# State space: TensorE's program written out for eight batches; ternary MLP: one stream of products over all batches

## The chip, the cores and the metric

The kernel runs on one core of one Trainium2 chip. The metric is the device time of one execution in microseconds. Its engines are TensorE (PE in the profile; PEld is its weight load), VectorE (DVE), ScalarE (ACT), GpSimd (POOL) and SyncE (SP, which here issues the DMAs). Each engine works through its own instruction stream in order and waits on semaphores that the others raise.

## The reference

Eight sublayers run one after the other on `x` of shape (8, 512, 256), each as `x = x + layernorm(f(layernorm(x)))`. The change touches the second and the third.

```python
# second sublayer: ternary MLP, FF = 1024
def _ternary(w):
    scale = jnp.maximum(jnp.mean(jnp.abs(w)), 1e-08)
    w_t = jnp.clip(jnp.round(w / scale), -1.0, 1.0)
    return w + jax.lax.stop_gradient(w_t - w)
h = jnp.einsum('bsd,fd->bsf', x, _ternary(W1)) + b1
h = jax.nn.gelu(h, approximate=False)
out = jnp.einsum('bsf,df->bsd', h, _ternary(W2)) + b2

# third sublayer: state space, 8 heads, state 64
proj = x @ W_in.T                     # x_inner, z, and B, C, dt of each head
x_conv = silu(causal_conv4(x_inner) + conv_b)
dt = softplus(dt_proj + dt_bias);  dA = exp(-exp(A_log) * dt);  dB = B_proj * dt
h_t = dA_t * h_{t-1} + dB_t x_t;  y_t = C_t h_t + D * x_t
out = (y * silu(z)) @ W_out.T
```

## The kernel before

All of `x` stays on the chip: 8 batches (NB) of 512 rows, each batch as four tiles of 128 rows. A sublayer is a function that gives each engine its own program; the programs meet through semaphores that count up. The helper `each_batch` (L60) writes a program as a hardware loop over the first seven batches and one body for the last. In a loop a wait's value is computed in a register from the batch number; in a body written out it is a constant. `NormIn` (L68) and `NormOut` (L142) are the layer norms before and after the function: statistics on DVE (four `bn_stats`, four `bn_aggr`, one add), the inverse square root on POOL (`pow`, L125 and L200), normalise on DVE (L120, L191), and, for the output, four adds into `x` on POOL (L207). DVE does the input norm of batch i+1 and the output norm of batch i-1 while batch i is multiplied.

**Ternary MLP** (`gelu_mlp`, L743). The weights are made ternary once. Per batch, PE turns the normed rows (8 transposes, L132), ACT rounds them to fp32r as `x_hi` (L904) and DVE makes the rest `x_lo` (`rest_of_x`, L822). FF is cut into eight parts f. `first_product(i, f)` (L929) is four products of 512 columns into one of four PSUM banks `psH[f % 4]`; ACT applies the gelu into a ring of four tiles (L912) and casts to `h_hi` (L915); DVE makes `h_lo` (`rest_of_h`, L827). `second_product(i, f)` (L938) waits for `h_lo` of f and is eight products of 256 columns that accumulate over f in the two banks `psO`. When all eight parts are in, DVE copies `psO` with the bias to `o` (`take_output`, L834), and only then may second product 0 of the next batch overwrite the banks (semaphore `o_taken`).

PE's order of one batch (L944) is first products 0 to 7 with second product f-3 behind first product f, the transposes of the next batch after first product 6, and second products 5, 6, 7 at the end; `x_ready` of the next batch is waited for behind them. DVE's order (L840) is take_output(i-1), rest_of_h 0 and 1, input statistics(i+1), rest_of_h 2, input normalise(i+1), rest_of_h 3, output statistics(i-1), rest_of_h 4, output normalise(i-1), rest_of_h 5 to 7, rest_of_x(i+1). DVE and POOL run body 0, a loop over batches 1 to 6, and body 7. ACT and PE run `each_batch`.

**State space** (`state_space`, L1120). The recurrence is done in chunks. Within a chunk it is a tree of LEVELS = 6 levels. At each level PE multiplies blocks of B and C (L1605, 128 products of 32 columns for both pairs k of heads), DVE copies the result to its place (L1302) and scales C (L1284 and L1291), and POOL scales B (L1415); the next level waits for all of these. Between the levels PE has other products: 512-column rows of W_in (L1544), head weights (L1670), transposes (L1684, L1554). After the sixth level come the transposes of B (L1614), more rows of W_in, the chunk states (L1627), the spread of step sizes (L1588, with filler products L1579), the products within chunks (L1642) and between them (L1658), rows of W_in for the next batch, and W_out (L1716). PE's body (L1662) is run by `each_batch` at L1732. DVE and POOL have body 0, a loop over 1 to 6 and body 7; ACT has `each_batch`.

Of the kernel before, what the change touches and what calls it, by code (L numbers as in the profile page):

```python
# [12 lines left out]
NB = 8  # L13
# [46 lines left out]
def each_batch(eng, body, ahead=1):  # L60

    with eng.Fori(0, NB - ahead) as i:
        body(i, True)
    for i in range(NB - ahead, NB):
        body(i, False)
# [674 lines left out]
FT = FF // P  # L740


def gelu_mlp(nc, g, tag, w):  # L743
# [5 lines left out]
    with ExitStack() as ctx:  # L749
        s = Common(nc, ctx, g.sems)  # L750
        a, z = g.open(s, tag)
        HB = 4
        AHEAD = 3
        x_hi = s.sb(tag + "x_hi", [P, EC, T], F32R)
        x_lo = s.sb(tag + "x_lo", [P, EC, T], F32R)
        RING = 4
# [20 lines left out]
        w_ready = s.sem(tag + "w_ready")  # L777
# [3 lines left out]
        act_ready = s.sem(tag + "act_ready")  # L781
        h_hi_ready = s.sem(tag + "h_hi_ready")
        h_ready = s.sem(tag + "h_ready")
        o_psum = s.sem(tag + "o_psum")
        o_taken = s.sem(tag + "o_taken")
        block = ctx.enter_context(nc.Block())

        @block.vector
        def _(eng):
            ve = nc.vector  # L790

            def limits(m):

                eng.wait_ge(sum_ready, m + 1)
                ve.tensor_scalar(half[:, m:m + 1], psO[m][:, 0:1], 1.0 / (E * FF), 1e-8, ALU.mult,
                                 ALU.max).then_inc(limit, 1)
                eng.wait_ge(limit, 5 * m + 1)
                ve.tensor_scalar(minus_half[:, m:m + 1], half[:, m:m + 1], -0.5, None, ALU.mult).then_inc(limit, 1)
                eng.wait_ge(limit, 5 * m + 2)
                ve.tensor_scalar(half[:, m:m + 1], minus_half[:, m:m + 1], -1.0, None, ALU.mult).then_inc(limit, 1)  # L800
                eng.wait_ge(limit, 5 * m + 3)

            def halves(v, m, j):

                if m:
                    return v.rearrange("p (a n) -> p a n", a=2)[:, j, :]
                return v.rearrange("p (c n) -> p c n", c=EC)[:, :, j * (FF // 2):(j + 1) * (FF // 2)]

            def make_ternary(m, j):
                if m:  # L810
                    eng.wait_ge(w_ready, 2)
                v = halves(raw[m], m, j)
                ve.tensor_scalar(halves(below[:, :], m, j), v, minus_half[:, m:m + 1], None,
                                 ALU.is_lt).then_inc(limit, 1)
                eng.wait_ge(limit, 5 * m + 4 + j)
                ve.scalar_tensor_tensor(halves(tern[m][:, :], m, j), v, half[:, m:m + 1], halves(below[:, :], m, j),
                                        ALU.is_gt, ALU.subtract).then_inc(w_ready, 1)

            def rest_of_x(n):
                for c in range(EC):  # L820
                    eng.wait_ge(x_hi_ready, n * EC + c + 1)
                    ve.tensor_tensor(x_lo[:, c, :], a.psT[c][:, :], x_hi[:, c, :].bitcast(F32),  # L822
                                     ALU.subtract).then_inc(x_ready, 1)

            def rest_of_h(i, f):
                eng.wait_ge(h_hi_ready, i * FT + f + 1)
                ve.tensor_tensor(h_lo[:, f, :], h_act[:, f % RING, :], h_hi[:, f, :].bitcast(F32),  # L827
                                 ALU.subtract).then_inc(h_ready, 1)

            def take_output(i):  # L830
                eng.wait_ge(o_psum, i + 1)
                z.free(eng, i)
                for j in range(2):
                    ve.tensor_tensor(o[:, 2 * j:2 * j + 2, :], psO[j][:, :], w["b2"], ALU.add).then_inc(o_taken, 1)  # L834
                eng.wait_ge(o_taken, i * 2 + 4)

            def source(t):
                return o[:, t, :]

            def body(i, before, more):  # L840

                if before:
                    take_output(i - 1)
                rest_of_h(i, 0)
                rest_of_h(i, 1)
                if more:
                    a.statistics(eng, i + 1)
                rest_of_h(i, 2)
                if more:
                    a.normalise(eng, i + 1)  # L850
                rest_of_h(i, 3)
                if before:
                    z.statistics(eng, i - 1, source, o_psum, 0)
                rest_of_h(i, 4)
                if before:
                    z.normalise(eng, i - 1, source)
                for f in range(5, FT):
                    rest_of_h(i, f)
                if more:
                    rest_of_x(i + 1)  # L860

            ve.memset(ones[:, :], 1.0).then_inc(ones_ready, 1)
            ve.memset(h_act[:, :, 0:1], 0.0).then_inc(h_ready, RING)
            ve.memset(o[:, 0, 0:1], 0.0).then_inc(o_taken, 2)
            g.begin_vector(eng)
            eng.wait_ge(g.weights[w["sem"]], w["count"])
            limits(0)
            rest_of_x(0)
            make_ternary(0, 0)
            make_ternary(0, 1)  # L870
            limits(1)
            make_ternary(1, 0)
            make_ternary(1, 1)
            g.settle_vector(eng)
            body(0, False, True)
            with eng.Fori(1, NB - 1) as i:
                body(i, True, True)
            body(NB - 1, True, False)
            g.ahead_vector(eng)
            take_output(NB - 1)  # L880
            g.end_vector(eng, source, o_psum, 0)
# [41 lines left out]
        @block.tensor  # L923
        def _(eng):
            def first_product(i, f):

                for c in range(EC):
                    for k, part in enumerate((x_hi, x_lo)):
                        mm = nc.tensor.matmul(psH[f % HB][:, :], W1[:, c, f * P:(f + 1) * P], part[:, c, :],  # L929
                                              start=c == 0 and k == 0, stop=c == EC - 1 and k == 1)  # L930
                mm.then_inc(h_psum, 1)

            def second_product(i, f):
                eng.wait_ge(h_ready, i * FT + f + 1 + RING)
                for t in range(TT):
                    for part in (h_hi, h_lo):

                        mm = nc.tensor.matmul(psO[t // 2][:, (t % 2) * E:(t % 2 + 1) * E],  # L938
                                              part[:, f, t * P:(t + 1) * P], W2[:, f, :],
                                              start=f == 0 and t % 2 == 0 and part is h_hi, stop=f == FT - 1,  # L940
                                              skip_group_check=True)
                return mm

            def body(i, more):  # L944
                eng.wait_ge(x_ready, i * EC + EC)
                for f in range(FT + AHEAD):
                    if f == FT // 2:
                        eng.wait_ge(w_ready, 2)
                    if f < FT:
                        first_product(i, f)  # L950
                    if f == FT - 2 and more:
                        a.tensor(eng, i + 1)
                    if f == AHEAD:
                        eng.wait_ge(w_ready, 4)
                        eng.wait_ge(o_taken, i * 2 + 2)
                    if f >= AHEAD:
                        mm = second_product(i, f - AHEAD)
                mm.then_inc(o_psum, 1)

            a.tensor(eng, 0)  # L960
            eng.wait_ge(ones_ready, 1)
            for m in range(2):
                eng.wait_ge(abs_ready, m + 1)
                nc.tensor.matmul(psO[m][:, 0:1], ones[:, :], abs_sum[:, m:m + 1], start=True,
                                 stop=True).then_inc(sum_ready, 1)
            eng.wait_ge(w_ready, 1)
            each_batch(eng, body)


def spiking_mlp(nc, g, tag, w):  # L970

    with ExitStack() as ctx:
# [3 lines left out]
        HB = 4  # L976
        AHEAD = 2
        h = s.sb(tag + "h", [P, FT, T])
# [99 lines left out]
        def _(eng):  # L1078
# [16 lines left out]
            def body(i, more):  # L1095
                eng.wait_ge(a.ready, i * EC + EC)
                for f in range(FT + AHEAD):
                    if f < FT:
# [21 lines left out]
def state_space(nc, g, tag, w):  # L1120
# [11 lines left out]
    with ExitStack() as ctx:  # L1132
        s = Common(nc, ctx, g.sems)
        a, z = g.open(s, tag, in_place=True)
# [397 lines left out]
        def _(eng):  # L1532
# [7 lines left out]
            def rows(at, use, cols):  # L1540

                ps = bank(at, use)
                for c in range(EC):
                    mm = te.matmul(ps[:, :], w["W_in"][:, c, cols:cols + P], xnT[:, c, 1:T + 1],  # L1544
                                   start=c == 0, stop=c == EC - 1)
                mm.then_inc(filled, 1)
# [182 lines left out]
                rows(front(0, X + j), X + j, j * P)  # L1729
            for p in range(NPAIR):  # L1730
                rows(front(0, C + p), C + p, 1536 + p * P)
            each_batch(eng, body)  # L1732


def rwkv_mix(nc, g, tag, w):
# [1215 lines left out]
```

## Time and profile before

| | us |
|---|---|
| median of 3 runs | 2417.66 |
| lowest, highest | 2412.66, 2419.92 |
| profiled execution, own time | 2424.52 |
| profiled execution, span | 2422.8 |
| mean granted TensorE clock (share of full) | 0.955 |

| engine | busy us | share of span |
|---|---|---|
| PE | 2175.1 | 90% |
| DVE | 1713.9 | 71% |
| ACT | 1058.9 | 44% |
| POOL | 963.8 | 40% |

The span runs from the first to the last instruction of the profiled execution; the shares are means over all eight sublayers. The MLP's products lie between 247.8 and 416.8 us of the span, the state space's PE program between about 421 and 1100 us. A row of a timeline gives the start, the duration, the engine, the line, the operation with output <- inputs, how many were merged, and in brackets the idle time of that engine before it with the operation that ended it. "issue" stands where the profile shows nothing that was waited for. Queue rows (PEldq) are instructions that the sequencer handles alone.

### The profile page before, as it was taken

To read this page: it belongs to the slowest core of one execution; us is meant where nothing else is said; L and a number is where in the kernel's file an instruction comes from. 1 tells how busy PE (TensorE), PEld (TensorE's weight loads), DVE (VectorE), ACT (ScalarE), POOL (GpSimd) and SP (SyncE) were. 2 spreads that over 40 slices of the span, in tenths; PEclk is the share of its full clock that TensorE was granted. 3 is DMA by queue.
4 is the path that set the end of the run, shared out by engine and by line. 5 is a ranking of instruction groups with operands and counts; after the bars stand their busy time and mean duration, and the time that the engine had idled before them with its cause. 6 is when DMAs were issued, how large, how long until landed. Compare 5 with 4: busy or idle time off the path is not lost. (4 is left out here: it accounts for less than half of the span.)

```text
span 2422.8 us, 55155 instructions
## 1 busy us (share of the span) xinstructions
PE 2175.1 (90%) x20916; PEld 1484.1 (61%) x20916; DVE 1713.9 (71%) x3765; ACT 1058.9 (44%) x1655; POOL 963.8 (40%) x846
## 2 busy tenths in 40 slices
PE   6999887899999999988889999969899999989995
PEld 4777777466656666666644544546566767666663
DVE  3765777577977787777868878769755555546887
ACT  3443655344344334424456666655333333333331
POOL 0121223455645564572312223233566555550111
PEclk9998889899999999999989999989999999999998
DMA  4000100000000000000000000010100000000000
GB/s 133 1 0 2 50 0 8 6 2 3 3 2 2 2 3 2 2 3 22 8 6 1 0 0 0 1 39 1 35 1 0 0 0 0 0 0 9 17 17 26
DMA packets 21602, 24.88 MB, mean 10 GB/s; under 512 B 3648, under 2 KB 20032, under 8 KB 21184
## 3 DMA queue, kind: packets, MB, share of 16 engines
q1 hardware_dynamic: 21440, 22.50, 2.9%
q8 instruction: 129, 2.11, 0.4%
q14 instruction: 33, 0.27, 0.0%
HBM read 18.30 MB, written 4.19 MB: 9 GB/s over the span
## 5 line engine op out<-in xcount | busy, mean ns | idle before, releaser
L2038 DVE TENSOR_SCALAR l_wts<-l_psS,l_k_norm 128x384 f32<-128x384 f32 (+3 forms) x512 | 242.9, 543 | 73.2 <-PE l_psS L2291 72.7
L200 POOL TENSOR_TENSOR out_rs<-out_ve,minus_half 128x4 f32<-128x4 f32 x64 | 70.3, 1098 | 479.4 <-DVE out_ve L185 479.3
L1544 PE MATMUL l_psT<-l_xnT,arena 128*128 128x512 f32 x512 | 240.3, 618 | 0.0
L2546 POOL TENSOR_TENSOR l_kv_lo<-l_kv,l_kv_hi 128x1024 fp32r<-128x1024 f32 x64 | 152.0, 2380 | 119.8 <-ACT l_kv_hi L2596 119.8
L125 POOL TENSOR_TENSOR in_rs<-in_ve,minus_half 128x4 f32<-128x4 f32 x64 | 73.7, 1151 | 264.8 <-DVE in_ve L112 264.7
L2180 ACT ACTIVATE l_wts<-l_wts,l_decay 128x1280 f32<-128x1280 f32 x128 | 166.2, 1359 | 6.7 <-DVE l_wts L2038 6.7
L1544 PEld LDWEIGHTS l_psT<-l_xnT,arena 128*128 128x128 f32 x512 | 98.2, 199 | 110.8 <-issue 100.1
L2104 POOL TENSOR_SCALAR_AFFINE_SELECT l_wts<-l_wts 128x512 f32<-128x512 f32 (+1 forms) x96 | 73.1, 792 | 185.0 <-ACT l_wts L2180 185.0
L207 POOL TENSOR_TENSOR x<-x,l_out_y 128x256 f32 (+1 forms) x172 | 129.4, 781 | 29.5 <-DVE l_out_y L191 29.5
L1605 PEld LDWEIGHTS l_psL<-l_Ct,l_Bt 64*64 64x64 f32 x6144 | 101.7, 136 | 53.2 <-issue 49.1
L2596 ACT CAST l_kv_hi<-l_kv 128x1024 fp32r<-128x1024 f32 x64 | 67.0, 1047 | 148.3 <-DVE l_kv L2469 147.9
L1605 PE MATMUL l_psL<-l_Ct,l_Bt 64*64 64x32 f32 x6144 | 109.4, 222 | 21.5 <-issue 7.8
L120 DVE TENSOR_SCALAR xn<-x,in_mv,in_rs 128x256 f32 (+1 forms) x224 | 101.1, 514 | 37.6 <-POOL in_rs L125 37.1
L1415 POOL TENSOR_TENSOR l_Bt<-l_Bt,l_tot 128x512 f32<-128x512 f32 x80 | 115.1, 1457 | 20.4 <-PE l_psL L1605 19.7
L1083 PE MATMUL l_psH<-l_xnT,arena 128*128 128x512 f32 x256 | 117.9, 592 | 1.2 <-ACT l_xnT L139 1.2
L2288 PE MATMUL l_psS<-l_q,l_kz 32*128 32x512 f32 (+3 forms) x1024 | 98.0, 474 | 23.2 <-DVE l_wts L2038 23.2
L1091 PE MATMUL l_psO<-arena,l_h 128*128 128x256 f32 x512 | 118.3, 379 | 0.0
L2692 PE MATMUL l_psC<-arena,l_headsT 128*128 128x256 f32 x512 | 116.2, 380 | 0.0
L1091 PEld LDWEIGHTS l_psO<-arena,l_h 128*128 128x128 f32 x512 | 96.5, 190 | 30.6 <-issue 19.8
L191 DVE TENSOR_SCALAR l_out_y<-o,out_mv,out_rs 128x256 f32<-128x256 f32 x172 | 88.9, 579 | 31.2 <-POOL out_rs L200 31.1
L2692 PEld LDWEIGHTS l_psC<-arena,l_headsT 128*128 128x128 f32 x512 | 94.9, 190 | 11.6
L180 DVE BATCH_NORM_STATS2 out_st<-o 128x6 f32<-128x256 f32 x256 | 89.5, 411 | 16.0 <-PEq L2402 13.0
(313 smaller groups left out, 5366.4 us busy)
## 6 DMA issues: line engine op xcount, KB each, us to landing
x<-x_dram SPq DMA_DIRECT2D x8, 512.0 KB, 7.8
arena<-l_W_dram SPq DMA_DIRECT2D x4, 1024.0 KB, 9.2
out_dram<-x SPq DMA_DIRECT2D x8, 512.0 KB, 2.9
arena<-l_W_in_dram SPq DMA_DIRECT2D x1, 2056.0 KB, 7.7
arena<-l_W_V_dram SPq DMA_DIRECT2D x1, 1024.0 KB, 5.8
arena<-l_W_O_dram SPq DMA_DIRECT2D x1, 1024.0 KB, 7.6
arena<-l_Wq_dram SPq DMA_DIRECT2D x2, 256.0 KB, 3.6
arena<-l_Wk_dram SPq DMA_DIRECT2D x2, 256.0 KB, 3.8
```

Source lines behind the costliest of these rows:

```text
L120: ve.tensor_scalar(self.xn[:, t:t + 1, :], self.x_tile(n, t), self.mv[:, t, 0:1], self.rs[:, t:t + 1], ALU.subtract, ALU.mult).then_inc(se ...
L207: self.nc.gpsimd.tensor_tensor(xt, xt, self.y[:, t:t + 1, :], ALU.add).then_inc(self.added, 1)
L1083: mm = nc.tensor.matmul(psH[f % HB][:, :], W1[:, c, f * P:(f + 1) * P], xnT[:, c, 1:T + 1], start=c == 0, stop=c == EC - 1)
L1091: mm = nc.tensor.matmul(half_bank(t), h[:, f, t * P:(t + 1) * P], W2[:, f, :], start=f == 0 and t % 2 == 0, stop=f == FT - 1, skip_group_c ...
L1415: gp.tensor_tensor(b, b, t[:, :, :, 1:2].to_broadcast([P, 2, T // (2 * m), m]), ALU.mult).then_inc(b_ready, 1)
L1544: mm = te.matmul(ps[:, :], w["W_in"][:, c, cols:cols + P], xnT[:, c, 1:T + 1], start=c == 0, stop=c == EC - 1)
L1605: mm = te.matmul(psL[2 * k + b][hf * DS:(hf + 1) * DS, at:at + 32], Bt[r, p, t:t + DS], late, start=True, stop=True, skip_group_check=True)
L2038: ins = ve.tensor_scalar(wts[:, f, 4 * par + k, cols(t)], psS[n % RING][:, T_COL[t][0] - first:T_COL[t][0] - first + T_COL[t][1]], k_norm[ ...
L2180: sc.activation(v, v, ACT.Exp, scale=decay[:, h:h + 1]).then_inc(exp_ready, 1)
L2288: mm = te.matmul(ps, lhs[slot, f, t * P:(t + 1) * P], q[slot, f, 0:n], start=t == REGIONS[j][0], stop=False, skip_group_check=True)
L2546: nc.gpsimd.tensor_tensor(kv_lo[t % 3][:, half, :, :], kv[n % 2][:, :, :], kv_hi[t % 3][:, half, :, :].bitcast(F32), ALU.subtract).then_in ...
L2692: mm = nc.tensor.matmul(psC[t][:, 0:E], headsT[:, t % 2, k, :], W_O[:, k, :], start=k == 0, stop=k == 7)
```

## The change

Two edits. In the state space, PE's `each_batch(eng, body)` becomes a Python loop that writes the body eight times, with constants; the other engines' programs stay as they are.

In the ternary MLP the order of PE and of DVE changes, with no product, copy or norm added or taken away. On PE, second products 6 and 7 of a batch are issued in the next batch, behind its first products 0 and 1, and the last raises `o_psum`; then come first products 2 and 3, the wait for `o_taken`, second product 0, first 4, second 1, first 5, the transposes of the next batch, second 2, first 6, first 7 (with a wait on `act_ready`, so that ACT has read the bank it overwrites), and second products 3, 4, 5. PE runs body 0, a loop over 1 to 6, body 7, and the last two second products. On DVE the input statistics of batch i+1 move to the head of the body, take_output(i-1) moves behind rest_of_h 1, and rest_of_x(i+1) moves ahead of rest_of_h 7. ACT and POOL are unchanged.

```diff
--- before.py
+++ after.py
@@ -750,7 +750,6 @@
         s = Common(nc, ctx, g.sems)
         a, z = g.open(s, tag)
         HB = 4
-        AHEAD = 3
         x_hi = s.sb(tag + "x_hi", [P, EC, T], F32R)
         x_lo = s.sb(tag + "x_lo", [P, EC, T], F32R)
         RING = 4
@@ -838,13 +837,12 @@
                 return o[:, t, :]
 
             def body(i, before, more):
-
-                if before:
-                    take_output(i - 1)
+                if more:
+                    a.statistics(eng, i + 1)
                 rest_of_h(i, 0)
                 rest_of_h(i, 1)
-                if more:
-                    a.statistics(eng, i + 1)
+                if before:
+                    take_output(i - 1)
                 rest_of_h(i, 2)
                 if more:
                     a.normalise(eng, i + 1)
@@ -854,10 +852,11 @@
                 rest_of_h(i, 4)
                 if before:
                     z.normalise(eng, i - 1, source)
-                for f in range(5, FT):
+                for f in range(5, FT - 1):
                     rest_of_h(i, f)
                 if more:
                     rest_of_x(i + 1)
+                rest_of_h(i, FT - 1)
 
             ve.memset(ones[:, :], 1.0).then_inc(ones_ready, 1)
             ve.memset(h_act[:, :, 0:1], 0.0).then_inc(h_ready, RING)
@@ -941,21 +940,32 @@
                                               skip_group_check=True)
                 return mm
 
-            def body(i, more):
+            def body(i, before, more):
                 eng.wait_ge(x_ready, i * EC + EC)
-                for f in range(FT + AHEAD):
-                    if f == FT // 2:
-                        eng.wait_ge(w_ready, 2)
-                    if f < FT:
-                        first_product(i, f)
-                    if f == FT - 2 and more:
-                        a.tensor(eng, i + 1)
-                    if f == AHEAD:
-                        eng.wait_ge(w_ready, 4)
-                        eng.wait_ge(o_taken, i * 2 + 2)
-                    if f >= AHEAD:
-                        mm = second_product(i, f - AHEAD)
-                mm.then_inc(o_psum, 1)
+                first_product(i, 0)
+                if before:
+                    second_product(i - 1, FT - 2)
+                first_product(i, 1)
+                if before:
+                    second_product(i - 1, FT - 1).then_inc(o_psum, 1)
+                first_product(i, 2)
+                first_product(i, 3)
+                eng.wait_ge(o_taken, i * 2 + 2)
+                eng.wait_ge(w_ready, 3)
+                second_product(i, 0)
+                eng.wait_ge(w_ready, 2)
+                first_product(i, 4)
+                second_product(i, 1)
+                first_product(i, 5)
+                if more:
+                    a.tensor(eng, i + 1)
+                second_product(i, 2)
+                first_product(i, 6)
+                eng.wait_ge(act_ready, i * FT + FT - HB)
+                first_product(i, 7)
+                eng.wait_ge(w_ready, 4)
+                for f in range(3, FT - 2):
+                    second_product(i, f)
 
             a.tensor(eng, 0)
             eng.wait_ge(ones_ready, 1)
@@ -964,7 +974,12 @@
                 nc.tensor.matmul(psO[m][:, 0:1], ones[:, :], abs_sum[:, m:m + 1], start=True,
                                  stop=True).then_inc(sum_ready, 1)
             eng.wait_ge(w_ready, 1)
-            each_batch(eng, body)
+            body(0, False, True)
+            with eng.Fori(1, NB - 1) as i:
+                body(i, True, True)
+            body(NB - 1, True, False)
+            second_product(NB - 1, FT - 2)
+            second_product(NB - 1, FT - 1).then_inc(o_psum, 1)
 
 
 def spiking_mlp(nc, g, tag, w):
@@ -1729,7 +1744,8 @@
                 rows(front(0, X + j), X + j, j * P)
             for p in range(NPAIR):
                 rows(front(0, C + p), C + p, 1536 + p * P)
-            each_batch(eng, body)
+            for i in range(NB):
+                body(i, i < NB - 1)
 
 
 def rwkv_mix(nc, g, tag, w):
```

## Rows read from the trace of the kernel before

**Rows 1.** The page, section 1: busy time, share of the span, instructions.

```profile
PE 2175.1 (90%) x20916; PEld 1484.1 (61%) x20916; DVE 1713.9 (71%) x3765; ACT 1058.9 (44%) x1655; POOL 963.8 (40%) x846
```

**Rows 2.** Busy by windows (PE, PEld, DVE, ACT, POOL; clock): an MLP batch, a state-space batch.

```profile
315.15:335.95 20.80, 17.79 (x106) 15.84 (x105) 15.71 (x38) 12.33 (x19) 6.14 (x6) 0.92 0.00 0
...
627.70:709.60 81.90, 77.00 (x1304) 50.40 (x1303) 65.30 (x116) 32.68 (x53) 45.44 (x35) 0.98 0.01 2
```

**Rows 3.** Timeline of PE, MLP: start, us, line, operands, [idle <- releaser].

```profile
300.47 0.40 PE L929 MATMUL l_psH<-l_x_hi,l_tern 128*128 128x512 f32 x1
...
301.40 0.28 PE L938 MATMUL l_psO<-l_tern,l_h_hi 128*128 128x256 f32 x1
...
302.34 0.40 PE L929 MATMUL l_psH<-l_x_hi,l_tern 128*128 128x512 f32 x1
...
304.06 0.36 PE L938 MATMUL l_psO<-l_tern,l_h_hi 128*128 128x256 f32 x1
...
310.39 0.55 PE L938 MATMUL l_psO<-l_tern,l_h_hi 128*128 128x256 f32 x1 [3.01 <-DVE l_h_lo L827]
```

**Rows 4.** Timeline of DVE, MLP, one batch.

```profile
315.18 1.29 DVE L834 TENSOR_TENSOR o<-l_psO,arena 128x512 f32<-128x512 f32 x2 [1.91 <-PE l_psO L938]
...
319.23 1.40 DVE L107 BATCH_NORM_STATS2 in_st<-x 128x6 f32 x4
...
321.04 0.69 DVE L827 TENSOR_TENSOR l_h_lo<-l_h_act,l_h_hi 128x512 fp32r<-128x512 f32 x1
322.65 1.38 DVE L120 TENSOR_SCALAR xn<-x,in_mv,in_rs 128x256 f32 x4 [0.91 <-POOL in_rs L125]
...
324.55 1.40 DVE L180 BATCH_NORM_STATS2 out_st<-o 128x6 f32<-128x256 f32 x4
...
327.96 2.21 DVE L191 TENSOR_SCALAR l_out_y<-o,out_mv,out_rs 128x256 f32<-128x256 f32 x4 [0.90 <-POOL out_rs L200]
330.08 2.94 DVE L827 TENSOR_TENSOR l_h_lo<-l_h_act,l_h_hi 128x512 fp32r<-128x512 f32 x3
332.95 1.28 DVE L822 TENSOR_TENSOR l_x_lo<-l_psT,l_x_hi 128x512 fp32r<-128x512 f32 x2
```

**Rows 5.** Timeline of ACT, MLP.

```profile
316.00 0.69 ACT L912 ACTIVATE l_h_act<-l_psH,arena 128x512 f32<-128x512 f32 x1 [6.08 <-PE l_psH L929]
316.72 0.62 ACT L915 CAST l_h_hi<-l_h_act 128x512 fp32r<-128x512 f32 x1
317.24 0.68 ACT L912 ACTIVATE l_h_act<-l_psH,arena 128x512 f32<-128x512 f32 x1
```

**Rows 6.** Timeline of POOL, MLP.

```profile
328.56 3.31 POOL L207 TENSOR_TENSOR x<-x,l_out_y 128x256 f32 x4 [0.64 <-DVE l_out_y L191]
```

**Rows 7.** Line 62 (the loop), state space; ns min/median/max, first and last start.

```profile
L62 PEldq COMPARE_BRANCH  x7: 83/3533/3736, 546.0 to 1037.4; - x7
```

**Rows 8.** Timeline of PE, state space: a loop pass, then the last body.

```profile
631.71 1.83 PE L1605 MATMUL l_psL<-l_Ct,l_Bt 64*64 64x32 f32 x111
634.66 0.47 PE L1605 MATMUL l_psL<-l_Ct,l_Bt 64*64 64x32 f32 x17 [1.12 <-issue]
...
653.90 2.22 PE L1605 MATMUL l_psL<-l_Ct,l_Bt 64*64 64x32 f32 x128 [1.14 <-POOL l_Bt L1415]
...
678.33 0.50 PE L1627 MATMUL l_psL<-l_xt,l_x_pad 64*64 64x64 f32 x10 [0.44 <-issue]
...
1041.24 2.12 PE L1605 MATMUL l_psL<-l_Ct,l_Bt 64*64 64x32 f32 x128
...
1068.77 0.54 PE L1605 MATMUL l_psL<-l_Ct,l_Bt 64*64 64x32 f32 x21 [1.17 <-issue]
```

**Rows 9.** DMA queue of instructions, one state-space batch: packets, MB, share.

```profile
q8 instruction: 12, 0.20, 1.1%
```

**Rows 10.** Timeline of DVE, state space, first level of a pass.

```profile
633.00 2.00 DVE L1291 TENSOR_TENSOR l_Ct<-l_Ct,l_dA 128x512 f32<-128x512 f32 x1 [0.59 <-PE l_psL L1605]
```

More of the change, by code:

```diff
@@ L840, in body @@
             def body(i, before, more):
+                if more:
+                    a.statistics(eng, i + 1)
+                rest_of_h(i, 0)
+                rest_of_h(i, 1)
                 if before:
                     take_output(i - 1)
-                rest_of_h(i, 0)
-                rest_of_h(i, 1)
-                if more:
-                    a.statistics(eng, i + 1)
                 rest_of_h(i, 2)
```

## The prediction

> **What bounds the kernel now.** I read the page first: TensorE (PE) is busy 90% of the span [rows 1]. That is a mean over eight sublayers, so I then took busy time by windows, one batch of each stage that the change touches [rows 2]. One batch of the ternary MLP takes 20.80 us: PE is busy 17.79, VectorE (DVE) 15.71, ScalarE (ACT) 12.33, GpSimd (POOL) 6.14, at a granted clock of 0.92. One batch of the state-space sublayer takes 81.90 us with PE busy 77.00. Then the timeline of PE in each stretch, for what it waits on, and the timelines of the other engines for what the new order will meet.
>
> In the MLP the batch boundary is the cost. A first product starts 0.93 us before the second product behind it, a second product takes 0.94 to the next, and the eight transposes 0.79 (302.34 + 0.93 to 304.06) [rows 3]. Eight of each and the transposes make 7.44 + 7.52 + 0.79 = 15.8 us of work at full clock. The rest of the 20.80 is 3.01 us idle before second product 5, until h_lo is there, and about 1.5 us because the products after that pause run at the lower of the two clock levels, plus small restarts [rows 2, 3]. Nothing of the next batch fills it: all of batch i's second products stand ahead of first product 0 of batch i+1, whose input is ready long before. ACT idles 6.08 us for the same reason [rows 5].
>
> **The MLP, part by part.** No arithmetic is added or removed; 64 first and 64 second products remain. Second products 6 and 7 of batch i-1 move behind first products 0 and 1 of batch i. So the 3 us wait goes, and what is late next has to be found. PE alone would allow a period of 15.8 us, ACT 12.3. DVE has 15.7 busy and its queue is in order, so its waits are added. Its pieces, from start to start [rows 4]: take_output 1.29, input statistics 1.81 (319.23 to 321.04), one rest_of_h 0.6, input normalise 1.3, output statistics 1.81, output normalise 2.13, three rest_of_h beside POOL's adds 2.87 (so 1.13 for each of two, 0.6 for the third), rest_of_x 1.2. The adds last 3.31 us [rows 6].
>
> I put them in the new order, with time 0 at the end of rest_of_x, where first product 0 may start. PE: first product 0 at 0, second 6 at 0.9, first 1 at 1.9, second 7 at 2.8 to 3.9, first 2, first 3, end 5.6. ACT: a gelu starts 1.13 us after its first product starts (three starts of 0.23 and the 0.40 of the last [rows 3]), a gelu and its cast end 1.34 later (316.00 to 317.34) and the pairs follow at 1.24 [rows 5]. So h_hi 0 is there at 2.5 and h_hi 1, whose product waited behind second product 6, at 4.4. DVE: rest_of_h 7 to 0.6; statistics to 2.4; rest_of_h 0 from 2.5 to 3.1; idle until 4.4; rest_of_h 1 to 5.0; take_output to 6.3; rest_of_h 2 to 6.9; input normalise to 8.2 (its POOL step is long done, so the old wait of 0.9 there is gone); rest_of_h 3 to 8.8; output statistics to 10.6; rest_of_h 4 to 11.2; wait for POOL to 12.2 (the 0.99 that stands between 324.55 + 1.81 + 0.6 and 327.96 now); output normalise to 14.3; rest_of_h 5 and 6 beside the adds to 16.6; rest_of_x to 17.8. PE meets two short waits in it: second product 0 waits for take_output, from 5.6 to about 6.4, and first product 0 of the next batch waits for rest_of_x, about 1 us. Neither is as long as the pause after which the clock fell. **DVE becomes the bound, at 17.8; I take 18.0 us a batch** with restarts, against 20.80: 2.8 us less.
>
> Six passes of the loop: 6 x 2.8 = 16.8. The first batch: input statistics now stand ahead of rest_of_h 0, so second product 0 starts 1.8 us later on a clock already low, but two second products are left to the next batch; about 0. The last batch has no input statistics, normalise or rest_of_x, as before, and gains about 1. **MLP: -18 us.** Bounds: if PE sets the pace again at a lowered clock (15.8 + two waits of 1 + 1.5) the period is 19.3, a gain of 9; if rest_of_h 1 finds its input without the 1.3 us wait, 16.7, a gain of 25.
>
> **The state space.** Eight bodies with constants replace seven passes and one body, for PE alone; DVE and POOL keep their loops. What goes: seven loop branches, the register arithmetic ahead of waits, and the jump. The branch itself lasts 3533 ns at the median [rows 7], but on PE's sequencer, while W_out's products queued before it still run: the first level product of a pass shows no idle before it (631.71) [rows 8]. So its length is not on the path. What is on PE's row is the stretch behind it: after 111 products PE idles 1.12 us for "issue" (634.66), with no engine named. In the last body, reached without a jump, the same level runs as one row of 128 in 2.12 us (1041.24), against 1.83 + 0.47 = 2.30 of running time in the loop. Each pass moves 12 instruction packets by DMA [rows 9].
>
> Here the Trainium skill speaks ("Runtime: NRT & Kernel Launch", section "Instruction fetch mechanics"): a taken branch outside the fetched window stalls for the fetch, while straight code is prefetched and its cost mostly hidden. Taken at its word, with the branch row as the price, 6 x 3.5 = 21 us would go. The trace agrees that taken branches are long here and that the page behind one comes late; it differs on the price, since the queue hides the branch.
>
> What of the 1.12 reaches the end of a batch? At the fifth level PE waits 1.14 us for POOL's L1415 (653.90) [rows 8]; arriving earlier only lengthens that wait unless POOL and DVE also are earlier. Both wait for the second half of level 0, which lies behind the gap, and DVE's first update of the level is slowed beside POOL's to 2.00 us [rows 10], where a DVE operation of 128x512 takes 0.6 in the MLP [rows 4]. With the half level 1.1 earlier POOL's two updates can follow each other and DVE's second is no longer slowed. Bounds 0 and 1.12; I take 0.8, nearer the upper since both engines stand behind it. Shorter issue (0.18 a level, of which the last levels lie under POOL) and the jump: 0.4. Against it: straight code stalls too. Every pass of the loop has an issue wait of 0.44 among the state products (678.33), and the last body has one of 1.17 inside the sixth level (1068.77) [rows 8]; unrolled, each batch lies otherwise on its instruction pages. I charge 0.2 more than now. Net 1.0 a pass, 6 passes: **-6 us**; bounds +4 (two such stalls per batch) and -14 (all issue waits gone).
>
> **Sum.** 2424.5 us (the profiled execution's own time, span 2422.8) - 18 - 6 = 2400.5. That execution is 6.9 above the median of the runs, 2417.66; from the median: 2394.
>
> **Rivals.** (A) As above: 2394, own range 2384 to 2405; 0.62. (B) The skill's rule nearly in full: straight code has no issue waits, DVE gets its level results before POOL, and the MLP comes near 17 us: -14 - 24, 2380; 0.15. For it: the clean level at 1041.24. Against: 1068.77 in the same body. (C) The MLP's chain through take_output, gelu and DVE is tighter than I drew it, or the clock still falls: 19.3 us a batch, gain 9, and the state space gives nothing: 2409; 0.18. For it: DVE has nothing to spare in my order, so each 0.3 us there is 0.3 a batch. (D) Slower: unrolled, the dense levels outrun the fetch. A stall of 1.17 in each of six levels of eight batches is 56 us, less 18 from the MLP: 2456; it decides from 2.3 us more per batch (two more stalls of 1.17), beyond which the MLP's gain is gone. For it: 1068.77. Against: long products of W_in stand between the first levels, and the first level of the last body has no stall (1041.24); 0.02. (E) The new order makes PE wait a whole take_output at each boundary, gain 0 to 5: 2414; 0.03.
>
> **How the numbers follow.** A measurement of this kernel tells about 0.3%, 7 us. Faster by more: A, B, nearly all of C: 0.93. Same: E and the edge of C: 0.05. Slower: 0.02. The range reaches from B to C: 2379 to 2409.
>
> **What would show it.** In the MLP: a period of about 18 us by windows, DVE busy 15.7 with one idle for h_hi 1 and one for out_rs; no PE idle of 3 us before L938; the granted clock near 1. In the state space: no branch on PE, no issue wait of 1.12 in level 0, a longer wait on L1415 at the fifth level, periods near 81 us. If the period there is under 80, B was right on the fetch; if issue waits of 1 us stand in dense levels of several batches, D's mechanism is real. An MLP period over 19 says that my order of DVE missed a dependence.

## The result

The changed kernel takes 2411.43 us in the median of 12 runs (2405.01 to 2419.69), the kernel before 2418.31 (2412.66 to 2423.68). The ratio is 0.9975 with an interval of 0.9964 to 0.9985: some 6 us faster, where 24 were forecast, and just outside the range given. The profiled execution has a span of 2403.3 us against 2422.8 and is the quickest of its kernel, so its trace shows where time went, and the runs say how much.

The trace splits so. At the MLP's first transposes (L132) it is 8.2 us earlier than before (232.96 against 241.19), in code that neither edit touches; the traces of all the kernels below reach this point between 233 and 241 us, so a difference between two whole spans can hold up to 8 us that no edit made. From there to the first product of the state space before took 180.0 us and after 161.2: 18.8 us gained. From there to the last product of W_out before took 678.4 and after 686.2: 8 us lost. The rest is equal within 0.5 us. In the changed file the lines of the MLP have shifted by one and those of the state space by 15, so the level product L1605 is L1620 now. Busy time by windows, one MLP batch and one of the longer state-space batches of the changed kernel (columns as in [rows 2]):

```profile
314.50:332.70 18.20, 16.48 (x107) 14.45 (x106) 15.67 (x39) 12.52 (x20) 5.80 (x7) 1.00 0.00 0
604.57:690.42 85.85, 78.15 (x1303) 51.82 (x1302) 66.61 (x116) 32.53 (x53) 45.16 (x34) 0.96 0.01 2
```

An MLP batch takes 18.20 us instead of 20.80, at full clock. The state-space batch takes 85.85 instead of 81.90 [rows 2], with more busy time on PE and a lower granted clock.

What PE waits for in the MLP over the loop's passes (us in total, times, longest), and DVE's timeline of one batch:

```profile
PE l_psH L928 <- DVE l_x_lo L821: 6.6, 6, 1.1
PE l_psO L937 <- DVE o L833: 3.1, 5, 0.6
```

```profile
282.98 0.69 DVE L826 TENSOR_TENSOR l_h_lo<-l_h_act,l_h_hi 128x512 fp32r<-128x512 f32 x1 [0.26 <-ACT l_h_hi L914]
284.87 0.69 DVE L826 TENSOR_TENSOR l_h_lo<-l_h_act,l_h_hi 128x512 fp32r<-128x512 f32 x1 [1.20 <-ACT l_h_hi L914]
285.48 1.28 DVE L833 TENSOR_TENSOR o<-l_psO,arena 128x512 f32<-128x512 f32 x2
...
292.80 2.23 DVE L191 TENSOR_SCALAR l_out_y<-o,out_mv,out_rs 128x256 f32<-128x256 f32 x4 [0.90 <-POOL out_rs L200]
294.95 2.37 DVE L826 TENSOR_TENSOR l_h_lo<-l_h_act,l_h_hi 128x512 fp32r<-128x512 f32 x2
297.25 1.27 DVE L821 TENSOR_TENSOR l_x_lo<-l_psT,l_x_hi 128x512 fp32r<-128x512 f32 x2
```

The 3.01 us of [rows 3] is gone. Two short waits stand in its place, 1.1 us for x_lo and 0.6 for take_output, and on DVE the two idles that the order leaves: 1.20 for h_hi 1 and 0.90 for POOL.

In the state space PE's timeline of that batch has three idles that matter:

```profile
604.57 2.13 PE L1620 MATMUL l_psL<-l_Ct,l_Bt 64*64 64x32 f32 x128
...
622.58 2.40 PE L1620 MATMUL l_psL<-l_Ct,l_Bt 64*64 64x32 f32 x128 [2.12 <-DVE l_SD L1317]
...
628.51 2.24 PE L1620 MATMUL l_psL<-l_Ct,l_Bt 64*64 64x32 f32 x128 [1.62 <-POOL l_Bt L1430]
...
638.06 0.53 PE L1620 MATMUL l_psL<-l_Ct,l_Bt 64*64 64x32 f32 x18 [1.05 <-issue]
```

Level 0 is whole now, 128 products in 2.13 us, against the row broken after 111 of [rows 8]. But the fourth level waits 2.12 us for DVE, a wait that before did not have, the fifth 1.62 for POOL (1.14 in [rows 8]), and the sixth is broken by an issue wait. What DVE and POOL did just before the 2.12, in this batch:

```profile
617.11 3.56 DVE L191 TENSOR_SCALAR o<-o,out_mv,out_rs 128x256 f32<-128x256 f32 x4
```

```profile
614.24 4.25 POOL L1430 TENSOR_TENSOR l_Bt<-l_Bt,l_tot 128x512 f32<-128x512 f32 x3
618.64 1.15 POOL L1430 TENSOR_TENSOR l_Bt<-l_Bt,l_tot 128x512 f32<-128x512 f32 x1
```

and the same in the next batch, where an issue wait of 0.58 us in the second level happened to make PE 0.9 us later at the third:

```profile
702.94 1.35 DVE L191 TENSOR_SCALAR o<-o,out_mv,out_rs 128x256 f32<-128x256 f32 x4
```

```profile
704.00 3.45 POOL L1430 TENSOR_TENSOR l_Bt<-l_Bt,l_tot 128x512 f32<-128x512 f32 x2 [0.93 <-PE l_psL L1620]
```

The kernel before had this hole in every pass:

```profile
644.58 1.35 DVE L191 TENSOR_SCALAR o<-o,out_mv,out_rs 128x256 f32<-128x256 f32 x4
```

```profile
641.73 2.99 POOL L1415 TENSOR_TENSOR l_Bt<-l_Bt,l_tot 128x512 f32<-128x512 f32 x2
645.93 3.16 POOL L1415 TENSOR_TENSOR l_Bt<-l_Bt,l_tot 128x512 f32<-128x512 f32 x2 [1.21 <-PE l_psL L1605]
```

DVE's output normalise takes 1.35 us when POOL idles for PE's level meanwhile, and 3.56 when POOL already scales B for the next level. The batch with the short one lasts 79.4 us. The five with a long one last 81.7 (one of them) and 84.5 to 85.9. Not all of that difference is the overlap: the short batch also has the full clock throughout, and the others 0.94 to 0.98.

### The profile page after: what moved, and what is told of

Same layout as the page of the kernel before. It is cut to its first block and busy times, and to the rows that moved or that the text cites. A ratio compares the mean times of both kernels' runs of the same rounds, so it can differ in the third digit from the quotient of the medians.

```text
span 2403.3 us, 54658 instructions
## 1 busy us (share of the span) xinstructions
PE 2158.1 (90%) x20916; PEld 1469.7 (61%) x20916; DVE 1719.1 (72%) x3765; ACT 1057.5 (44%) x1655; POOL 959.8 (40%) x846
## 5 line engine op out<-in xcount | busy, mean ns | idle before, releaser
L1620 PEld LDWEIGHTS l_psL<-l_Ct,l_Bt 64*64 64x64 f32 x6144 | 100.8, 138 | 57.7 <-issue 39.1
L1620 PE MATMUL l_psL<-l_Ct,l_Bt 64*64 64x32 f32 x6144 | 108.2, 223 | 25.3 <-DVE l_SD L1317 10.6
L1430 POOL TENSOR_TENSOR l_Bt<-l_Bt,l_tot 128x512 f32<-128x512 f32 x80 | 109.5, 1384 | 13.1 <-PE l_psL L1620 12.1
L191 DVE TENSOR_SCALAR l_out_y<-o,out_mv,out_rs 128x256 f32<-128x256 f32 x172 | 89.1, 581 | 31.1 <-POOL out_rs L200 31.1
```

The lines of the kernel that those rows point to most:

```text
L1430: gp.tensor_tensor(b, b, t[:, :, :, 1:2].to_broadcast([P, 2, T // (2 * m), m]), ALU.mult).then_inc(b_ready, 1)
L1620: mm = te.matmul(psL[2 * k + b][hf * DS:(hf + 1) * DS, at:at + 32], Bt[r, p, t:t + DS], late, start=True, stop=True, skip_group_check=True)
```

## The experiments

The theory after the result: the MLP gained what was forecast; the unrolled state space lost it again, by the overlap of L191 with POOL's update, by issue waits of straight code, or by both. The rival: the two traces differ by chance and both edits do little.

**Each edit alone.** First the new MLP with the state space in its loop, then the reverse.

```diff
-            for i in range(NB):
-                body(i, i < NB - 1)
+            each_batch(eng, body)
```

> The MLP's new order alone, the state space as before (PE in a loop). Theory (the MLP gains 2.6 us a batch as the trace of after shows, and the state space loses what is missing): the MLP period stays 18.2 us and the state space's level 0 to level 0 stays 81.8, so 18 to 22 us faster than before, ratio 0.991 to 0.9925, and faster than the full change by 10 to 15 us. Rival (the two edits are both near nothing, and the execution profiled of before was a slow one of its kind): ratio 0.996 to 0.999.

> The state space's PE program written out, the MLP as before. Theory (PE comes early to the third level, POOL then scales B beside DVE's output normalise, which stretches from 1.35 to 3.56 us, and the batch gets longer): 9 to 14 us slower than before, ratio 1.004 to 1.006, periods of 84 to 86 us in most batches. Rival (the unrolling gains 6 us, as predicted, and the MLP lost its gain somewhere): ratio 0.9975.

The MLP alone: 2424.81 us, ratio 1.0029 (1.0015 to 1.0042), slower. The unrolling alone: 2437.44, ratio 1.0085 (1.0064 to 1.0106), 20 us slower. The theory had the second one's sign and undersized it; the first it missed altogether. Yet the MLP's batches last 18.20 us in that trace too. The loss is in the state space, whose program nobody had changed. PE there, one pass of the loop:

```profile
616.59 0.30 PE L1620 MATMUL l_psL<-l_Ct,l_Bt 64*64 64x32 f32 x5
619.80 3.17 PE L1620 MATMUL l_psL<-l_Ct,l_Bt 64*64 64x32 f32 x123 [2.90 <-issue]
622.90 5.82 PE L1559 MATMUL l_psT<-l_xnT,arena 128*128 128x512 f32 x8
```

Behind the jump PE has 5 products, not 111, before it waits for "issue", 2.90 us instead of 1.12 [rows 8], and the long products after it run at the lower clock level: 5.82 us for the eight that take 3.71 elsewhere. Passes last 83 to 87.4 us. In the trace of the unrolling alone L191 takes 3.58 us and PE waits behind it in six batches, 2.1 us in five of them, 12.0 us in all; in the full change it is five batches and 10.6 us.

**The same change without the overlap.** Two ways: POOL waits until DVE has normalised, and PE comes later by one filler product.

```diff
                 for L in range(1, LEVELS + 1):
+                    if before and L == 3:
+                        eng.wait_ge(z.normed, i * TT)
                     for k in range(2):
                         update(i, L, k)
```

```diff
                 for L in range(LEVELS):
+                    if L == 2 and i:
+                        keep_busy(1)
                     for k in range(2):
                         level(i, L, k)
```

> The full change, and POOL waits ahead of its third-level update until DVE has normalised the output of the batch before (one wait on a semaphore that exists; no work added). Theory (the overlap of the two is the cost): DVE's L191 goes back to 1.35 us a batch, level 3 starts 15.5 to 16.8 us after level 0 instead of 18.0, the batches take 80 to 82 us instead of 84 to 86, and the kernel is 12 to 20 us faster than the full change, ratio to before 0.989 to 0.992. Rival (the instruction fetch of straight code is the cost): the issue waits stay, no more than 3 us are gained, ratio 0.996 to 0.998.

> The full change with one filler product of 512 columns (0.9 us, its result is not used) on PE ahead of the third level in each batch but the first, so that PE is as late there as the loop made it. Theory (arriving early is what costs): level 3 starts at about 16.9 us instead of 18.0, L191 takes 1.35 us, batches of 80 to 83 us, 6 to 14 us faster than the full change although PE has 6 us more to do. Rival (straight code pays for instruction fetch): about 6 us slower than the full change.

POOL's wait: 2407.16 us, ratio 0.9956 (0.9940 to 0.9973). PE's filler: 2401.99, ratio 0.9936 (0.9921 to 0.9951). In both traces DVE's row is short again, here with the filler:

```profile
614.47 1.34 DVE L191 TENSOR_SCALAR o<-o,out_mv,out_rs 128x256 f32<-128x256 f32 x4
```

```profile
623.42 2.36 PE L1620 MATMUL l_psL<-l_Ct,l_Bt 64*64 64x32 f32 x128 [1.33 <-POOL l_Bt L1430]
...
633.80 0.55 PE L1620 MATMUL l_psL<-l_Ct,l_Bt 64*64 64x32 f32 x22 [1.05 <-issue]
```

More work on PE made the kernel 9 us faster (0.9936 against 0.9975, intervals apart), which the fetch rival forbade. POOL's wait fell short of its 12 to 20 us, at about 5, and the intervals of 0.9956 and 0.9975 overlap; but its trace shows the effect in the stage itself, with PE's program unchanged: seven batches, from the first level product of the first to that of the last, take 577.7 us instead of 584.1, and PE's waits for DVE's copy fall from 10.6 us to nothing. The overlap is a real cost, and not the whole: the issue wait stays, in the third batch of the filler's trace (the rows above), which lasts 84.5 us, and the sixth, 85.1, while the others last 82.

**The place of the loop's head.** The new theory, to be tested: PE fetches its program in blocks of 256 instructions, and after the jump back only the block of the target is there; the new MLP program is longer and moved the loop's head from the early part of a block to its end. It can be tested without touching loop or MLP, by fillers ahead of the loop, where PE waits 5.6 us for DVE anyway; each is four instructions.

```diff
+            for _ in range(11):          # 53, 4, 35 in the others
+                te.matmul(psY[0][0:DS, 0:32], w["W_in"][0:DS, 0, 0:DS], w["W_in"][0:DS, 0, 0:32], start=True,
+                          stop=True, skip_group_check=True)
             each_batch(eng, body)
```

> The MLP's new order, the state space in its loop, and ahead of that loop, where PE waits 5.6 us anyway, 11 filler products (two passes of two instructions each, so 44 instructions), which put the loop's head back at the place within a block of 256 PE instructions that it had in the kernel before. Theory (the MLP does gain its 19 us; its PE program is longer, this moved the loop's head, and the page behind the jump then comes late after 5 products instead of 111): level 0 is broken after 111 products again with 1.1 us of issue wait, periods of 81.8 us instead of 83 to 87.4, ratio to before 0.991 to 0.993, 24 us faster than the new order alone. Rival (the new order itself, or what it leaves behind, slows the next stage): ratio stays at 1.001 to 1.004.

> The kernel before, with 53 filler products (212 instructions) ahead of the state space's loop, so that its head lies where the new MLP order had put it. Nothing else changes. Theory (the place of the loop's head on its instruction pages costs it): level 0 is broken after 5 products by about 2.9 us, the next long products run at the lower clock, periods of 83 to 87.5 us, 18 to 30 us slower than before, ratio 1.008 to 1.013. Rival: only the fillers' own time, 0 to 8 us, ratio 1.000 to 1.003.

> As the run with 11 fillers, but with 4 (16 instructions), which by count puts the loop's head within the first few instructions of a block of 256. Theory (what counts is how many products PE has from the first block before it needs the second): level 0 is broken only near its end, by at most 1 us, periods of 81 to 82.5 us, ratio 0.990 to 0.993. Rival (another cause than the block): no order by place, periods of 83 to 87.

> As before, with 35 fillers (140 instructions), which by count puts the loop's head near the middle of a block. Theory: level 0 is broken after about 62 products by 1.5 to 2.2 us, periods between the two others, 82 to 84 us, ratio 0.993 to 0.997. Rival: as with 11 fillers, or as with none.

PE behind a jump in each, in the order 11, 53 (on the kernel before), 4, 35 fillers:

```profile
606.71 1.83 PE L1620 MATMUL l_psL<-l_Ct,l_Bt 64*64 64x32 f32 x110 [0.20 <-issue]
609.57 0.48 PE L1620 MATMUL l_psL<-l_Ct,l_Bt 64*64 64x32 f32 x18 [1.03 <-issue]
```

```profile
633.84 0.31 PE L1605 MATMUL l_psL<-l_Ct,l_Bt 64*64 64x32 f32 x6
636.37 2.51 PE L1605 MATMUL l_psL<-l_Ct,l_Bt 64*64 64x32 f32 x122 [2.22 <-issue]
638.81 4.85 PE L1544 MATMUL l_psT<-l_xnT,arena 128*128 128x512 f32 x8
```

```profile
605.77 2.12 PE L1620 MATMUL l_psL<-l_Ct,l_Bt 64*64 64x32 f32 x124
608.67 0.30 PE L1620 MATMUL l_psL<-l_Ct,l_Bt 64*64 64x32 f32 x4 [0.78 <-issue]
```

```profile
621.39 1.13 PE L1620 MATMUL l_psL<-l_Ct,l_Bt 64*64 64x32 f32 x63
623.88 1.59 PE L1620 MATMUL l_psL<-l_Ct,l_Bt 64*64 64x32 f32 x65 [1.36 <-issue]
625.40 5.11 PE L1559 MATMUL l_psT<-l_xnT,arena 128*128 128x512 f32 x8
```

The break falls where the count of instructions put it: 110, 6, 124 and 63 products, two instructions each, for shifts of 44, 212, 16 and 140.

| kernel | median us | ratio to before (interval) | break in level 0 after |
|---|---|---|---|
| new MLP, loop, 11 fillers | 2395.54 | 0.9930 (0.9910 to 0.9950) | 110 |
| new MLP, loop, 4 fillers | 2401.32 | 0.9944 (0.9923 to 0.9964) | 124 |
| new MLP, loop, none | 2424.81 | 1.0029 (1.0015 to 1.0042) | 5 |
| new MLP, loop, 35 fillers | 2439.42 | 1.0099 (1.0077 to 1.0121) | 63 |
| old MLP, loop, none | the kernel before | 1 | 111 |
| old MLP, loop, 53 fillers | 2442.36 | 1.0122 (1.0099 to 1.0145) | 6 |

The first and the last rows of this table settle it: the same loop at its old place lets the new MLP gain 17 us by the ratio (20 by the medians), and the kernel before, with its loop moved, loses 29 by the ratio (26 by the medians). With 35 fillers I expected a middling time and got the worst of the new MLP's. Its trace has a second break per pass, in the sixth level,

```profile
652.00 2.04 PE L1620 MATMUL l_psL<-l_Ct,l_Bt 64*64 64x32 f32 x111
655.11 0.44 PE L1620 MATMUL l_psL<-l_Ct,l_Bt 64*64 64x32 f32 x17 [1.08 <-issue]
```

so a border other than the one behind the jump can cost time too. Seven of its batches take 13 us more than without fillers: 2 us of that are issue waits in the levels (17.8 against 15.8), the rest is PE at a lower clock (the table further down). Few of the borders cost anything. A level is 128 products of two instructions, 256 in all, so each level holds about one border. Of the 48 levels in the trace of the full change, four have an issue wait of more than 0.2 us: 1.05 and 1.16 in the sixth level of two batches, 0.58 and 0.74 in a third batch. Counted through PE's recorded instructions, the four stand at the same place in a block of 256, to within one instruction. The place is a condition for the wait, then, and what else it takes is open.

**Straight code, shifted.** On the kernel with the filler ahead of the third level, 32 more small fillers ahead of the first body.

> As the run with the filler ahead of the third level (PE program written out), and 32 small filler products (128 PE instructions, half a block) ahead of the first body, where PE waits. Theory (straight code stalls where a block of 256 PE instructions begins or ends inside the dense fifth and sixth levels, and the bodies are about 97 instructions longer than a multiple of 256): the two long batches of 84 to 85 us move from the third and sixth to the second and seventh batch (counting from one), the others stay near 82, same time within 4 us. Rival (the long batches have another cause): they stay the third and the sixth.

2406.25 us, ratio 0.9957 (0.9941 to 0.9973). The issue waits in the sixth level did move to the second and the seventh batch (0.98, below, and 1.06), but those last only 82.4 and 82.8; the long one, 84.7, is the fourth, with a wait of 1.47:

```profile
553.96 0.78 PE L1620 MATMUL l_psL<-l_Ct,l_Bt 64*64 64x32 f32 x39 [0.98 <-issue]
```

```profile
720.12 0.31 PE L1620 MATMUL l_psL<-l_Ct,l_Bt 64*64 64x32 f32 x6 [1.47 <-issue]
```

So the waits go by the place in the block, as said: the shift was half a block, and the new waits stand at the same place in a block as the old ones, counted as above. Which batch gets long does not follow from the wait alone. The granted clock falls in some of them and not in others, and that part I did not settle.

**Waits and clock.** What PE did in seven batches, from the first level product of the first batch to that of the last, in the traces (us):

| kernel | length | PE busy | PE idle | of it issue waits in the levels | clock |
|---|---|---|---|---|---|
| the kernel before | 575.95 | 545.02 | 30.9 | 6.1 | 0.97 |
| the full change | 584.07 | 546.85 | 37.2 | 3.5 | 0.96 |
| full change, POOL waits | 577.70 | 547.71 | 30.0 | 3.3 | 0.95 |
| old MLP, unrolled | 588.82 | 550.74 | 38.1 | 2.9 | 0.95 |
| new MLP, loop, 11 fillers | 571.89 | 541.84 | 30.1 | 6.0 | 0.98 |
| new MLP, loop, none | 599.09 | 558.20 | 40.9 | 15.8 | 0.94 |
| new MLP, loop, 35 fillers | 612.57 | 570.26 | 42.3 | 17.8 | 0.93 |

The products are the same in all seven, so a longer busy time is the same work at a lower clock. The overlap is idle time: 37.2 against 30.0 us. The bad place of the loop's head is both: of its 27 us (599.1 against 571.9), 11 are idle and 16 are PE at the lower clock. The issue waits of the unrolled program are fewer than those of the loop at its old place. With the overlap gone its idle is as that loop's, and the 6 us that it stays behind (577.7 against 571.9) are clock alone. This is not the work of issue waits: three of its batches have no issue wait in a level and a clock of 0.96, where the same batches of the loop at its old place have one each and 0.98 to 1.00. What lowers the clock there is not shown.

**The MLP once more.** First product 1 ahead of second product 6, on the kernel with 11 fillers.

```diff
                 first_product(i, 0)
+                first_product(i, 1)
                 if before:
                     second_product(i - 1, FT - 2)
-                first_product(i, 1)
-                if before:
                     second_product(i - 1, FT - 1).then_inc(o_psum, 1)
```

> As the run with the MLP's new order and the state space's loop at its old place, and in the MLP first product 1 now ahead of second product 6 of the batch before. Theory (DVE is the MLP's bound and idles 1.3 us for h_hi 1): that idle shrinks by 0.6 to 0.7, second product 0 no longer waits for take_output, the period falls from 18.2 to 17.5 us, 4 to 5 us faster than that run, ratio to before 0.989 to 0.992. Rival (PE's own waits set the period): 18.2 stays.

2396.91 us, ratio 0.9923 (0.9906 to 0.9941): the same as without it. The period is 18.07 us, not 17.5, though second product 0 no longer waits for take_output. DVE's idle for h_hi 1 did fall, by the 0.65 expected, and came back at once as an idle for h_hi 2, which had been covered:

```profile
304.91 0.69 DVE L826 TENSOR_TENSOR l_h_lo<-l_h_act,l_h_hi 128x512 fp32r<-128x512 f32 x1 [0.55 <-ACT l_h_hi L914]
305.52 1.28 DVE L833 TENSOR_TENSOR o<-l_psO,arena 128x512 f32<-128x512 f32 x2
307.45 0.69 DVE L826 TENSOR_TENSOR l_h_lo<-l_h_act,l_h_hi 128x512 fp32r<-128x512 f32 x1 [0.65 <-ACT l_h_hi L914]
```

## Why the prediction was wrong

**The MLP, right in mechanism and size.** DVE became the bound. The period was put at 17.8 to 18.0 us and is 18.20; second product 0 waits 0.63 us (0.8 put), first product 0 1.1 (about 1), DVE idles 1.20 for h_hi 1 (1.3) and 0.90 for POOL, and the clock stays at its full level. The -18 us came as -18.8 in the trace, and as -17 to -20 in the runs where the state space is the same as before. (One figure in its chain is off: three starts of 0.23 and 0.40 are 1.09, not 1.13. Nothing hangs on it.)

**The state space, where the sum failed.** The term "net 1.0 a pass, -6 us" is the step that failed, in its sign: the stage got 8 us longer in the trace. Level 0 and its jump did what was said (2.13 us, no break). The pass-on of 0.8 us had the wrong consequence. I asked whether POOL and DVE would be earlier, and they are; I did not ask what POOL would then meet. Before, POOL idled ahead of its third-level update until PE's product was there, and DVE's normalise ran in that hole. With PE early the hole closes, L191 takes 2.2 us more, and DVE is on the path to the fourth level, which starts 18.0 us after level 0 instead of 16.9. The prediction had the price at hand, a DVE update at 2.00 us beside POOL's [rows 10], and did not ask it of L191. The Trainium skill states the rule ("SBUF — State Buffer", section "SBUF: two separate sides"): VectorE in a two-port mode and GpSimd take one pair of ports by exclusive lock for a whole instruction, and the loser waits. The trace agrees: the four parts of L191 take 0.40 us each alone and up to 1.38 beside POOL, and two of the long ones end 0.15 us after the POOL instruction that they ran beside. In seven batches PE waits 10.6 us for DVE's copy, where before it waited for none, and 3.0 less for POOL; that is the loss.

The second part is "I charge 0.2 more than now" for issue waits. In sum this step was kind to the change: in the levels they fall from 6.1 us over seven batches to 3.5, as level 0 loses its 1.1 a pass. The batches of the unrolled program differ: some have none, others one of 1.05 to 1.16 or two of 0.58 and 0.74. What the sum left out is the clock; it took PE's speed in this stage as unchanged. With the overlap removed (0.9936 and 0.9956) the unrolled program is still no better than the loop at a good place (0.9930): in the traces 6 us of lower clock stand against it, and what makes the clock fall there stays open. In the full change the two batches without an issue wait that last 84.5 us have 0.94, and the one with two issue waits has 1.00. Rival D named the issue waits of unrolled code with a chance of 0.02 and asked for 2.3 us a batch to reach the other side. Fetch alone did not reach it. All together, the unrolling costs 16 to 20 us by the medians against the loop at its old place (2411.4 against 2395.5, and 2437.4 against 2417.4).

The Trainium skill's rule on fetch ("Runtime: NRT & Kernel Launch", section "Instruction fetch mechanics") also says that code comes in blocks of 256 instructions. I used its sentence on branches and not that one. By the block the loop's head would count, and by the price of a branch alone it would not. The runs agree with the block to within one product in four placements. The same section calls the crossing of a boundary mostly hidden. The trace of the full change agrees by count, with no issue wait over 0.2 us in 44 of 48 levels; the other four cost 0.6 to 1.2 us.

What I could not have read from the sum at all is that the two edits are not independent. The MLP's edit alone is slower (1.0029), because it moves another stage's loop on its blocks; the unrolling takes that loop away, and so the pair is faster than either: 1.0029 and 1.0085 alone, 0.9975 together. Against the kernel as it would have been without the unrolling, the unrolling is worth 13 us; against the loop at its old place it costs 16.

## What to carry to other kernels

When an engine comes earlier, look on both sides of the idle that it removes: another pair of engines may have been using that hole, and with GpSimd and VectorE the price of closing it can exceed the gain. A long loop (some 2,720 recorded PE instructions a pass here) with many small instructions behind its head can have a time that depends on where its head lies in a block of 256; an edit anywhere ahead of it on the same engine moves it, so measure an edit together with a few fillers ahead of such a loop before crediting or blaming it. Here that spread was 44 us (2395.5 to 2439.4), over twice what the MLP's edit was worth.

## What the runs showed of the hardware

The issue wait behind a jump, by the products that PE had done since the jump: 2.2 to 2.9 us behind 5 or 6 (12 passes in two traces), 1.3 to 2.2 behind 63 (six passes), 0.7 to 1.1 behind 110 or 111 (12 passes in two traces), 0.5 to 1.2 behind 124 (six passes). It gets shorter with the work that PE has meanwhile, up to 110; from there to 124 no difference shows. The lower clock followed the longer ones in the rows above: the eight long products behind the waits of 2.90, 2.22 and 1.36 us take 5.82, 4.85 and 5.11 us, in the traces with waits of 1.03 and 0.78 they take the usual 3.70. The branch instruction's own 3.5 us [rows 7] were in no kernel on the path: PE idled at most 0.36 us ahead of the first product behind a jump. And one filler product of 0.9 us a batch, on the busiest engine, made a kernel 9 us faster.
